# A fused attention and mixture-of-experts kernel: loads, splits and gathers reordered at four seams

**Profiler page.** How to read it: one execution, slowest core, us unless ns; L and a number is a source line. 1 busy time by engine, 2 the same in 40 slices (tenths; PEclk the granted TensorE clock), 3 DMA queues, 4 the chain that set the end, 5 groups by cost and what they waited for, 6 DMA issues and landing times. The chain is left out here.

```text
span 3500.5 us, 57376 instructions
## 1 busy us (share of the span) xinstructions
PE 3453.4 (99%) x19864; PEld 2226.3 (64%) x19864; DVE 2165.2 (62%) x5314; ACT 1604.9 (46%) x3331; POOL 2070.3 (59%) x1598
## 2 busy tenths in 40 slices
PE   7999999999999999999999999999999999999999
PEld 5888787888876555555555555555555555555487
DVE  6455454545544333777777777777777777777344
ACT  3232222223221111666666666666666666666611
POOL 1333342333334232887978887897889788878800
PEclk9999999999999999999999999999999999999999
DMA  5333233333325997222022203221220222030186
GB/s 183 106 111 108 84 102 114 105 105 114 105 81 165 324 316 242 58 68 65 26 65 69 62 24 71 63 52 36 68 64 28 65 68 62 24 80 29 35 305 246
DMA packets 259882, 358.68 MB, mean 102 GB/s; under 512 B 89628, under 2 KB 99356, under 8 KB 259672
## 3 DMA queue, kind: packets, MB, share of 16 engines
q1 hardware_dynamic: 232936, 326.36, 31.0%
q0 software_dynamic: 17920, 12.82, 1.8%
q10 hardware_dynamic: 8816, 16.82, 1.3%
HBM read 234.16 MB, written 121.38 MB: 102 GB/s over the span
## 5 line engine op out<-in xcount | busy, mean ns | idle before, releaser
L1540 ACT ACTIVATE prb<-banks 128x512 f32<-128x512 f32 (+3 forms) x2560 | 1158.2, 557 | 639.4 <-PE banks L1637 630.8
L1564 DVE TENSOR_REDUCE mx<-banks 128x1 f32<-128x512 f32 x1496 | 957.5, 681 | 333.6 <-PE banks L1622 333.6
L398 POOL DMA_INDIRECT tab_s<-pay,slot x384 | 377.5, 983 | 728.3 <-DVE tokf L693 475.4
L1482 POOL TENSOR_TENSOR rows<-rows,prb 128x1024 f32<-128x1024 f32 x252 | 596.5, 2394 | 0.0
L1567 DVE CUSTOM_DVE_ANT_0 banks<-banks,bias 128x384 f32<-128x384 f32 x981 | 498.6, 525 | 116.7 <-PE banks L1622 114.8
L1649 PE MATMUL ops<-prb,vst 128*32 128x512 f32 (+3 forms) x5120 | 557.2, 534 | 3.3 <-POOL prb L1463 3.3
L1637 PE MATMUL banks<-w_hi,x_hi 97*128 97x512 f32 (+2 forms) x1280 | 494.6, 397 | 3.2 <-DVE ones_b L1557 1.7
L1637 PE MATMUL banks<-w_lo,x_lo 97*128 97x512 f32 (+2 forms) x1280 | 484.7, 396 | 1.3 <-ACT prb L1540 0.5
L1622 PE MATMUL banks<-x_lo,w_lo 96*128 96x512 f32 (+2 forms) x1280 | 463.5, 375 | 0.0
L1622 PE MATMUL banks<-x_hi,w_hi 96*128 96x512 f32 (+2 forms) x1197 | 436.5, 377 | 0.0
L756 PE MATMUL acc<-x_hi,w_hi 128*128 128x512 f32 x1088 | 429.8, 395 | 1.9 <-DVE qk_lo L595 1.9
(11 more groups left out here) (174 smaller groups left out, 4206.1 us busy)
## 6 DMA issues: line engine op xcount, KB each, us to landing
wgu<-in_e_gu SPq DMA_DIRECT2D x24, 1408.0 KB, 8.1
rows<-in_x SPq DMA_DIRECT2D x16, 1024.0 KB
xn_s<-rows SPq DMA_DIRECT2D x16, 1024.0 KB, 5.1
y_sb<-in_x SPq DMA_DIRECT2D x16, 1024.0 KB
q_hi_s<-qk_hi SPq DMA_DIRECT2D x16, 1024.0 KB
q_lo_s<-qk_lo SPq DMA_DIRECT2D x16, 1024.0 KB
base<-y_sb SPq DMA_DIRECT2D x16, 1024.0 KB
w_hi<-q_hi_s SPq DMA_DIRECT2D x64, 256.0 KB, 8.3
```

Of the source, the lines that this page charges most:

```text
L398: nc.gpsimd.indirect_dma_start(t["tab"], bass.IndirectOffsetOnAxis(ap=slot[:, i, k:k + 1], axis=0), pay[:, i, k, :], None, bounds_check=E ...
L1482: nc.gpsimd.tensor_tensor(acc4, acc4, prb[:, slot(bg, n, pr)], ALU.add).then_inc(add_done, 1)
L1540: nc.scalar.activation(prb[:, slot(bg, k, h // 2), h % 2, q0:CH], bank("score", bg, GROUP * k + h)[:, q0:CH], ACT.Exp, scale=SCALE).then_i ...
L1564: V.tensor_reduce(mx[:, h * NKT + qt, j:j + 1], held[:, 0:wr], AX.X, ALU.max).then_inc(mred_done, 1)
```

**Timings so far.**

| | before |
|---|---|
| median of 3 runs | 3495.92 us (3495.91 to 3498.3) |
| the profiled execution's own time | 3502.2 us |
| its span in the profile | 3500.5 us |
| granted TensorE clock, mean share of full speed | 0.996 |
| TensorE (PE) busy | 3453.4 us, 99% |
| VectorE (DVE) busy | 2165.2 us, 62% |
| GpSimd (POOL) busy | 2070.3 us, 59% |
| ScalarE (ACT) busy | 1604.9 us, 46% |
| DMA | 358.68 MB, mean 102 GB/s |

**Task.**

```python
xn = layernorm(x)
q, k, v = xn @ Wq, xn @ Wk, xn @ Wv          # 16 heads, 4 key/value heads, 32 wide
attn = softmax(causal(q @ k.T / sqrt(32))) @ v @ Wo
logits = xn @ gate_w.T                        # 32 experts in 8 groups
probs  = softmax(logits masked to the 3 best groups)
topk_w, topk_idx = top_k(probs, 6)            # weights times 16
pos  = place of the (token, choice) pair in its expert's list; valid = pos < 96
slot = expert * 96 + pos
y_e  = (silu(xb @ Wg) * (xb @ Wu)) @ Wd       # xb: up to 96 rows of each expert
ffn  = sum over choices of topk_w * y_e[slot] + shared expert (704 wide)
out  = x + attn + ffn
```

**Patch.** The first load of x goes ahead of all others, in four quarters with semaphores of their own; the constants are loaded from ScalarE's queue. In the first chunk the splits of x and of the weights alternate in another order, and a transpose starts when its own tile is normalized. In the last chunk the store of a tile's table entries waits for the lot two tiles back, the routing matmuls stand behind one product instead of ahead of all, and the gather of expert 0's rows moves from the end of stage one to the start of stage M. In the last attention group one more lot of four steps is summed partly on TensorE.

```diff
@@ sync, stage one
-            sp.dma_start(ident[:], t["ident"]).then_inc(cst_in, 16)
-            sp.dma_start(uppf[:], t["upper"]).then_inc(cst_in, 16)
-            sp.dma_start(cst[:], t["cst"]).then_inc(cst_in, 16)
-            sp.dma_start(g_f[:], t["w_g"]).then_inc(g_in, 16)
-            sp.dma_start(x_sb[:], chunk(x_d, 0)).then_inc(x_in, 16)
-            sp.wait_ge(init_v, 7)
-            sp.dma_start(t["xn"][T:T + CAP, :], xn[0:CAP, 0, :]).then_inc(tab_init, 16)
-            sp.dma_start(t["base"][T:T + CAP, :], xn[0:CAP, 0, :]).then_inc(tab_init, 16)
+            for i in range(NT):
+                sp.dma_start(x_sb[:, i, :], x_d[0][:, i, :]).then_inc(x_first[i], 16)
             for n, (src, hi, lo, cols) in enumerate(pieces):
+                if n == LATE:
+                    sp.wait_ge(ln_done, NT)
+                    sp.dma_start(x_sb[:], chunk(x_d, 1)).then_inc(x_in, 16)
                 if earlier(n):
                     sp.wait_ge(w_lo_done, earlier(n)[-1] + 1)
                 sp.dma_start(staged(n), src).then_inc(w_in[place[n]], 16)
...
-            sp.wait_ge(ln_done, NT)
             sp.dma_start(chunk(xn_d, 0), xn[:]).then_inc(xn_out, 16)
-            sp.dma_start(x_sb[:], chunk(x_d, 1)).then_inc(x_in, 16)
@@ gpsimd, stage one, last chunk
             for i in range(NT):
-                store_entries([i])
-                if i < NT - 1:
-                    pool.wait_ge(tab_out, 16 * TOPK * (NT * (NC - 1) + i + 1))
-            pool.wait_ge(vt_done, NC)
-            pool.wait_ge(xn_out, 16 * NC)
-            pool.wait_ge(car["tok_in"], 16)
-            gather_rows(nc, t, car, 0)
+                if i > 1:
+                    pool.wait_ge(tab_last[i - 2], 16 * TOPK)
+                store_entries([i], tab_last[i])
@@ scalar, stage one
+            act.dma_start(cst[:], t["cst"]).then_inc(cst_in, 16)
+            act.dma_start(uppf[:], t["upper"]).then_inc(cst_in, 16)
+            act.dma_start(ident[:], t["ident"]).then_inc(cst_in, 16)
+            act.dma_start(g_f[:], t["w_g"]).then_inc(g_in, 16)
+            act.wait_ge(init_v, 4)
+            act.dma_start(t["xn"][T:T + CAP, :], xn[0:CAP, 0, :]).then_inc(tab_init, 16)
+            act.dma_start(t["base"][T:T + CAP, :], xn[0:CAP, 0, :]).then_inc(tab_init, 16)
             deviation(0)
...
-            whi(range(NEAR))
+            whi(range(KC))
...
-            xhi(0)
-            whi(range(NEAR, LATE))
+            xhi(0, (0, 1))
+            whi(range(KC, NEAR))
+            xhi(0, (2, 3))
+            whi(range(NEAR, NEAR + 2))
+            logits(0)
+            whi(range(NEAR + 2, LATE))
...
-            act.wait_ge(tab_out, 16 * NT * TOPK * NC)
+            act.wait_ge(tab_out, 16 * NT * TOPK * (NC - 1))
+            for landed in tab_last:
+                act.wait_ge(landed, 16 * TOPK)
             act.dma_start(car["ids"], t["tab"].rearrange("(s e) w -> s e w", e=E)).then_inc(car["tok_in"], 16)
@@ vector, stage one, first chunk
-            wlo(range(NEAR))
-            xlo(0)
-            wlo(range(NEAR, LATE))
+            xlo(0, (0, 1))
+            wlo(range(KC))
+            xlo(0, (2, 3))
+            wlo(range(KC, LATE))
@@ tensor, stage one
+                        if begin and k == 0:
+                            pe.wait_ge(ln_done, i + 1)
                         last = nc.tensor.transpose(xtp[:, k % 2, i * P:(i + 1) * P],
...
-                    if n == (6 if nxt else 0):
+                    if n == (6 if nxt else 1):
                         pe.wait_ge(mask_done, c + 1)
@@ gpsimd, stage M
-            for n in range(1, NQ):
+            pool.wait_ge(car["tok_in"], 16)
+            for n in range(NQ):
                 gather(n)
@@ stage B
         def direct(bg, gi):
-            return bg == END and fours[gi] >= NK - AHEAD + 4
+            return bg == END and fours[gi] >= NK - AHEAD - 4
```

More of the change, by code:

```diff
@@ L234, in stage_a @@
         x_in = sem("x_in")
+        x_first = [sem(f"x_first{i}") for i in range(NT)]
         xr_in = sem("xr_in")
@@ L238, in stage_a @@
         y_out = car["base_out"]
+        tab_last = [sem(f"tab_last{i}") for i in range(NT)]
         tab_out = sem("tab_out")
@@ L393, in _, with store_entries @@
             pool.wait_ge(tab_init, 48)
-            def store_entries(tiles):
+            def store_entries(tiles, landed=tab_out):
                 for i in tiles:
@@ L400, in store_entries @@
                             pay[:, i, k, :], None, bounds_check=E * CAP - 1, oob_is_err=False,
-                        ).then_inc(tab_out, 16)
+                        ).then_inc(landed, 16)
             with pool.Fori(0, NC - 1) as c:
@@ L442, in _, with xhi, logits @@
             nc.scalar.activation(gw[:, :, 0:E], g_f[:], ACT.Copy).then_inc(g_hi_done, 1)
-            whi(range(NEAR))
-            def xhi(c):
-                for k in range(KC):
+            whi(range(KC))
+            def xhi(c, ks=range(KC)):
+                for k in ks:
                     act.wait_ge(xt_done, c * KC + k + 1)
                     nc.scalar.activation(x_hi[:, k, :], xtp[:, k % 2, :], ACT.Copy).then_inc(xhi_done, 1)
+            def logits(c):
+                act.wait_ge(acc_done, c * NACC + 1)
+                nc.scalar.activation(l_f[:], acc[0:2 * E, 0, :], ACT.Copy).then_inc(l_done, 1)
             def body(c, nxt, begin=False):
@@ L454, in high @@
                     nc.scalar.activation(qk_hi[:, i, :], acc[:, (i + 2) % ACCB, :], ACT.Copy).then_inc(qhi_done, 1)
-                act.wait_ge(acc_done, c * NACC + 1)
-                nc.scalar.activation(l_f[:], acc[0:2 * E, 0, :], ACT.Copy).then_inc(l_done, 1)
+                if not begin:
+                    logits(c)
                 act.wait_ge(acc_done, c * NACC + 2)
@@ L528, in _, with ln_stats @@
             dve.wait_ge(init_v, 7)
-            def ln_stats(c):
-                dve.wait_ge(x_in, c * 16 + 16)
+            def ln_stats(c, begin=False):
+                if not begin:
+                    dve.wait_ge(x_in, c * 16)
                 for i in range(NT):
+                    if begin:
+                        dve.wait_ge(x_first[i], 16)
                     V.bn_stats(out=stats[:, i, :], in_=x_sb[:, i, :]).then_inc(x_free, 1)
@@ L570, in xlo @@
                                     ALU.subtract).then_inc(xlo_done, 1)
-            ln_stats(0)
+            ln_stats(0, True)
             ln_variance(0)
@@ L738, in _, with transposes @@
             M = nc.tensor.matmul
-            def transposes(c, ks=range(KC)):
-                pe.wait_ge(ln_done, c * NT + NT)
+            def transposes(c, ks=range(KC), begin=False):
+                if not begin:
+                    pe.wait_ge(ln_done, c * NT + NT)
                 for k in ks:
@@ L845, in _ @@
             pe.wait_ge(cst_in, 48)
-            transposes(0)
+            transposes(0, begin=True)
             pe.wait_ge(init_v, 7)
```

**Predicted.** The prediction took TensorE, busy 99% of the span, to bound the kernel and summed 3495.9 - 5.6 - 2.5 - 2.0 + 0.8 = 3486.6 us, between 3481.5 and 3491.5.

**Effect.** Run time stayed within half a per cent, down by 0.33%.

The changed kernel takes 3486.00 us (median of 7 runs, 3483.93 to 3486.41) against 3496.06 us for the kernel before on the same chip (7 runs, 3495.86 to 3498.92). The ratio is 0.9967, with a 95% interval of 0.9958 to 0.9976: 10.1 us, or 0.3%, faster. The profiled execution took 3486.41 us with a span of 3484.7 us. That of the kernel before took 3502.2 us and was itself some 6 us above its median, so the two profiles differ by 15.8 us and not by 10: in it a chunk took 67.5 us or more in most of the fourteen between the first and the last, in all the other profiles of this study 67.3 us. That part (5.6 us) is left out of what follows; no run tells what caused it.

The account below looks back on a forecast made before the run.

Parts of the forecast that it names:

- the four terms: Forecast's sum over the kernel: opening minus 5.6, last chunk minus 2.5, last group minus 2.0, moved gather plus 0.8 us.
- The opening: First chunk: x loaded first, in quarters, lets TensorE's gate products start some 5.6 us earlier: minus 5.6 us.
- the step that gave it: Opening: low halves of the transposed rows no longer queue behind eight weight pieces on VectorE, so gate products start 5.6 us earlier.
- The last group: Last attention group: a 2.4 us wait for GpSimd's masking goes, four matmuls of 0.11 us each come: minus 2.0 us net.
- The step that failed took the 2.4 us wait as the whole price: Last attention group: of 3.3 us of waits for GpSimd's masking, only the one of 2.4 us was counted as saved.
- The mask in the last chunk: Last chunk: one product of a dozen matmuls covers TensorE's 2.6 us wait for the mask: minus 2.5 us.
- VectorE's last sums end the stage: Border of stage one: VectorE's last sums end the stage, so the waits of the table stores are off the path.
- The waits of the table stores: Border of stage one: these waits are off the path, so their removal gives nothing.
- The moved gather: Start of stage M: expert 0's gather lands about when TensorE wants its rows, or slightly late: plus 0.8 us.
- have slack: Start of stage M: the weights of experts 1 to 3 wait for the moved gather but have slack; no cost counted.

**Why the prediction was right.**

The change made the kernel 10.1 us faster (3496.06 to 3486.00 us; 10.8 us in a second comparison, 3498.41 to 3487.61) because it shortens TensorE's waits at three seams, and with the mask's and the last group's wait the slow clock behind it. In the two profiles the opening gives 3.9 us, the last chunk with its border 6.5 us and the last attention group 4.4 us. Of that, 4.7 us is lost again between the border and the last group, in stage M, where the moved gather holds up weight loads. The forecast was 3486.6 us, in the right direction and within a microsecond. The closeness is luck: two of the four terms were wrong about the mechanism and a third was mis-sized, and the errors cancelled. The last chunk and the last group gave 6.4 us more than the forecast had, the opening and the moved gather together 5.6 us less.

- **The opening, forecast at 5.6 us, was right in size, though not by the step that gave it.** With the old opening put back into the changed kernel the time was 5.2 us below the kernel before, against 10.1 to 10.8 us for the whole change: 4.8 to 5.6 us. From the start to chunk 1 the three profiles with the old opening took 97.6 to 100.0 us, the five with the new one 92.5 to 93.9. The forecast had the first gate products start 5.6 us sooner; they started 3.4 us sooner (20.09 us instead of 23.44). More came later in the first chunk, where the old order can make TensorE wait for the low halves of q (2.3 and 2.7 us in two of three profiles, with the granted clock at 0.50 after it). The forecast had the amount and not this second part.
- **The last group, forecast at 2.0 us, was mis-sized.** With that part undone the kernel was 6.6 us below the kernel before, so it is worth 3.5 to 4.2 us, and 4.2 us between the same two points of the profiles. The step that failed took the 2.4 us wait as the whole price. Both waits on GpSimd's masks went, 3.3 us, and the clock behind the longer one no longer fell (0.72 and 0.86 of full speed in two stretches of 4 us in the kernel before, 1.00 in the kernel after in the same steps). Where the clock did not fall behind the same waits, in another profile, they cost 3.3 us.
- **The mask in the last chunk, forecast at 2.5 us, rests on the step that VectorE's last sums end the stage, and that step was wrong.** GpSimd, with the gather of expert 0's rows, held the border: it was done with the stage's block at 1118.19 us, 1.9 us after the gather had landed and 4.05 us after the end of its issue, with VectorE idle for the last 2.6 us. With the mask's place changed alone the time did not fall (3499.00 us against 3497.79), and TensorE waited 7.75 us at the border. Only with the gather out of stage one, or started sooner, does the shorter chunk count; then the chunk with its border is 6.5 us shorter, being the wait for the mask (2.6 us), the border (2.2 us) and the slow clock behind the first (1.7 us). The slow clock behind the border did not go: stage M started at 0.50 for some 10 us before and after.
- **The waits of the table stores, forecast as worth nothing, were worth 1.2 us** in medians beside each other (3488.85 against 3487.61 us), too little to be sure of its size. With them put back GpSimd issues its last store 8 us later and is done with the stage at 1103.96 us instead of 1098.5, behind VectorE; TensorE waits 3.3 us at the border against 1.1.
- **The moved gather, forecast to cost 0.8 us, costs some 3 to 4.** That it would land about when TensorE wants its rows was right: it landed at 1106.40 us, and TensorE took the rows at 1106.44. The step that failed was that the weights of experts 1 to 3 "have slack". SyncE waits for the gather ahead of their loads, 4 us into the stage; TensorE then waited 2.4 us for one of them in the first profile, 5.3 us in four waits in another, with the clock at 0.50 behind the wait of the first and not behind those of the other. With the gather put back at the end of stage one the kernel took 3483.34 us, 14.4 us below the kernel before (3497.79 us beside it), though its border is 1.7 us longer. This part of the change is a loss here; its direction rests on the profiles, since the interval of that ratio (0.9946 to 0.9973) overlaps that of the whole change (0.9958 to 0.9976).

What stays open: how long TensorE waits for weights in stage M differs from execution to execution (0.9 to 5.3 us in the five profiles with the gather behind the border, 0 to 0.7 us in the three with it ahead), and so does the slow start of stage M, some 7 to 11 us at 0.50; nothing was tried that tells why.

**What to carry to other kernels.**

Before counting a saving ahead of a barrier, find which engine opens the barrier: an engine that idles in front of it after its last work tells you that something else does, and what GpSimd has issued a few microseconds earlier counted here until it had landed. The view of the block's last line shows each engine's end. Work that gets out of a stage's end and into the next one's start moves everything that queues behind it, here the weight loads. And a wait of a few microseconds on a busy TensorE is to be priced with the slow clock that may follow it: the last group's 3.3 us of waits were worth 3.3 us in one profile and about 4 in two others.

**What the hardware showed.**

- GpSimd was done with stage one's block only after its own indirect transfers had landed, even where no instruction waits for them. Its DRAIN there ended 1.9 us after the last landing in seven of the eight profiles, while 4.0 to 6.3 us had passed since the end of the last issue, and 2.6 us after it in the eighth. ScalarE did not wait in this way: its DRAIN behind the load of the indices took 0.14 to 0.16 us in all eight and ended 1.1 to 1.2 us before that load landed.
- A short wait of TensorE can bring the granted clock to 0.50, and its length alone did not tell when. Of eleven waits of 1.9 to 2.8 us inside a stage, behind the opening, eight were followed by some 3 us at 0.50; three were not (1.94, 2.43 and 2.47 us). Waits of 1.2 us in the first chunk were not, but the one of 1.05 us at the border was, and 0.50 then lasted some 7 to 10 us in the sparse work of stage M's start.
